# A token mixture stage of all experts, replaced by route, expert and combine stages

## The chip, the cores and the metric

The kernel runs on one core of a Trainium2 chip. The metric is the device time of one execution in microseconds (us). Three runs of the kernel before took 2645.03, 2646.47 and 2651.49 us; the median, 2646.47, is the time before. The engines are TensorE (PE in the profile, its weight loads PEld), VectorE (DVE), ScalarE (ACT), GpSimd (POOL) and SyncE (SP). SP does no arithmetic here; it issues DMAs. POOL issues the indirect ones.

## The reference

The input is 3000 tokens of 640 numbers (8 x 750 rows of 320, joined in pairs). Three blocks follow each other: a token mixture, a linear attention, and a second mixture (feed-forward). Only the first is changed:

```python
nx = _ln(xk.reshape(-1, d * K), ln_pre_g, ln_pre_b)        # 3000 x 640
shared = _swiglu(nx, shared_w12, shared_w3)                # 640 -> 2 x 128 -> 512
logits = nx @ router_w.T + router_b                        # 8 experts
probs = jax.nn.softmax(logits, -1)
w, idx = jax.lax.top_k(probs, TOPK)                        # TOPK = 2
w = w / (jnp.sum(w, -1, keepdims=True) + 1e-20)
combine = jnp.sum(jax.nn.one_hot(idx, E, dtype=nx.dtype) * w[..., None], axis=1)
hid = jnp.einsum('td,efd->tef', nx, experts_w12)
gate, val = jnp.split(hid, 2, axis=-1)
act = jax.nn.silu(gate) * val
eo = jnp.einsum('teh,eoh->teo', act, experts_w3)
routed = jnp.einsum('teo,te->to', eo, combine)
out = _ln(shared + routed, ln_post_g, ln_post_b)           # 3000 x 512
```

The reference computes every expert for every token and weights six of the eight with zero.

## The kernel before

`build` (L1910) calls five phases one after the other, with a barrier of all engines between them: `moe_phase` with the tag "tok" (the token mixture), `kv_phase` and `query_phase` (the attention), `moe_phase` with the tag "ffn", `expert_phase` ("ex") and `combine_phase` ("cb"). Names in the profile begin with these tags.

The 3000 tokens are 24 tiles of 125, taken three at a time: 8 blocks of 375. Every product is in three matmuls, since each operand is split into a high and a low part (`three`, L74: L76, L77 and L78).

The token stage is dense. Its nine chunks are the eight experts and the shared one, each with 128 hidden numbers; for each block all nine run. A chunk is a gate and an up product over five slices of the 640 numbers (2 x 5 x 3 = 30 matmuls of 376 columns, `tok_gu`), SiLU on ACT, the product and its split on DVE and ACT, and the down product for three tiles (9 matmuls of 512 columns, `tok_dn`). DVE adds each result, times the token's weight for that expert, to the block's sum (L743 and L747). The expert weights come in once, in the first block, and stay. SP loads x block by block (L305, L321, L339); POOL stores the normalised sums (L393).

The feed-forward mixture is routed already. Its `moe_phase` computes the shared expert, stores the normalised tokens and the ids of each expert's tokens (POOL scatters, L387; SP stores and loads at L318, L339, L328). `expert_phase` works in units of 256 tokens of one expert: SP streams the unit's weights with a block number held in a register (L1587 to L1596), POOL loads its ids (L1630) and gathers its tokens (L1639), TensorE transposes and multiplies. `combine_phase` gathers two rows for each token (L1887) and adds them (L1896).

## Time and profile before

| | us |
|---|---|
| median of the runs (2645.03 to 2651.49) | 2646.47 |
| span of the profiled execution | 2649.2 |
| TensorE busy in it | 2238.7 (85%) |
| DVE busy | 1548.3 (58%) |
| ACT busy | 932.7 (35%) |
| POOL busy | 254.4 (10%) |
| token stage, start to the next phase's first DMA | 636.81 |

The profiled execution's own time is its span. The stages follow each other behind barriers, so the busy shares are averages over stages with different limits, and each stage is read by itself. TensorE's clock is granted at one of two levels; the column for it gives 1.00 for the full 2.4 GHz and 0.50 for 1.2 GHz.

### The profile page before, as it was taken

To read this page: it belongs to the slowest core of one execution; us is meant where nothing else is said; L and a number is where in the kernel's file an instruction comes from. 1 tells how busy PE (TensorE), PEld (TensorE's weight loads), DVE (VectorE), ACT (ScalarE), POOL (GpSimd) and SP (SyncE) were. 2 spreads that over 40 slices of the span, in tenths; PEclk is the share of its full clock that TensorE was granted. 3 is DMA by queue.
4 is the path that set the end of the run, shared out by engine and by line. 5 is a ranking of instruction groups with operands and counts; after the bars stand their busy time and mean duration, and the time that the engine had idled before them with its cause. 6 is when DMAs were issued, how large, how long until landed. Compare 5 with 4: busy or idle time off the path is not lost. (4 is left out here: it accounts for less than half of the span.)

```text
span 2649.2 us, 38045 instructions
## 1 busy us (share of the span) xinstructions
PE 2238.7 (85%) x13126; PEld 2020.8 (76%) x13126; DVE 1548.3 (58%) x3518; ACT 932.7 (35%) x1736; POOL 254.4 (10%) x311
## 2 busy tenths in 40 slices
PE   4999999992899599999999993766789499999950
PEld 3899989992687499999999992656678489999940
DVE  4666667663776465555555553545556566666634
ACT  3333323320443343333333331322223156666620
POOL 0000000000001000000000000111112122221135
PEclk9999999996899799999999997888899799999975
DMA  4200000002232421110111003211110167777736
GB/s 118 75 27 27 27 27 10 7 10 84 91 129 103 133 82 55 56 52 6 56 55 55 2 13 105 77 51 45 38 35 13 62 215 236 243 240 236 236 114 204
DMA packets 116578, 228.53 MB, mean 86 GB/s; under 512 B 23924, under 2 KB 40996, under 8 KB 116436
## 3 DMA queue, kind: packets, MB, share of 16 engines
q1 hardware_dynamic: 76580, 145.82, 16.6%
q0 software_dynamic: 32272, 58.49, 7.3%
q10 hardware_dynamic: 7584, 22.40, 2.5%
q8 instruction: 80, 1.31, 0.2%
q14 instruction: 62, 0.51, 0.1%
HBM read 168.99 MB, written 57.53 MB: 86 GB/s over the span
## 5 line engine op out<-in xcount | busy, mean ns | idle before, releaser
L76 PE MATMUL tok_gu<-tok_x_hi,tok_w_hi 128*128 128x376 f32 x720 | 243.7, 338 | 0.0
L78 PE MATMUL tok_gu<-tok_x_hi,tok_w_lo 128*128 128x376 f32 x720 | 240.0, 333 | 0.0
L77 PE MATMUL tok_gu<-tok_x_lo,tok_w_hi 128*128 128x376 f32 x720 | 239.6, 333 | 0.0
L76 PE MATMUL ex_gu<-ex_x_hi,ex_w_hi 128*128 128x256 f32 x744 | 210.8, 283 | 3.8 <-issue 3.8
L78 PE MATMUL ex_gu<-ex_x_hi,ex_w_lo 128*128 128x256 f32 x744 | 210.8, 283 | 0.0
L77 PE MATMUL ex_gu<-ex_x_lo,ex_w_hi 128*128 128x256 f32 x744 | 210.1, 282 | 0.0
L76 PE MATMUL q_qp<-q_x_hi,q_wq_hi 128*128 128x376 f32 x512 | 172.1, 336 | 36.5 <-DVE q_wq_lo L1432 34.8
L78 PE MATMUL q_qp<-q_x_hi,q_wq_lo 128*128 128x376 f32 x512 | 172.3, 337 | 0.0
L77 PE MATMUL q_qp<-q_x_lo,q_wq_hi 128*128 128x376 f32 x512 | 172.0, 336 | 0.0
L1410 ACT ACTIVATE q_rel<-q_qp,q_bias 128x376 f32<-128x376 f32 x128 | 73.6, 575 | 263.5 <-PE q_qp L78 263.5
L76 PE MATMUL q_wp<-q_wo_hi,q_a_hi 128*125 128x512 f32 x384 | 161.2, 420 | 0.1
L1444 DVE TENSOR_SCALAR q_ex<-q_qp,q_bias 128x376 f32<-128x376 f32 x128 | 77.8, 608 | 138.2 <-ACT q_rel L1410 137.7
L78 PE MATMUL q_wp<-q_wo_hi,q_a_lo 128*125 128x512 f32 x384 | 151.7, 395 | 0.0
L77 PE MATMUL q_wp<-q_wo_lo,q_a_hi 128*125 128x512 f32 x384 | 151.6, 395 | 0.0
L76 PE MATMUL ffn_gu<-ffn_x_hi,ffn_w_hi 128*128 128x376 f32 (+1 forms) x384 | 137.5, 358 | 4.1 <-DVE rt_next L704 4.1
L76 PEld LDWEIGHTS ex_gu<-ex_x_hi,ex_w_hi 128*128 128x128 f32 x744 | 135.4, 182 | 5.8 <-issue 4.4
L552 ACT ACTIVATE tok_sil<-tok_gu 128x375 f32<-128x375 f32 x72 | 34.8, 483 | 295.0 <-PE tok_gu L78 295.0
L76 PEld LDWEIGHTS tok_gu<-tok_x_hi,tok_w_hi 128*128 128x128 f32 x720 | 135.2, 188 | 1.7
L77 PEld LDWEIGHTS ex_gu<-ex_x_lo,ex_w_hi 128*128 128x128 f32 x744 | 135.5, 182 | 1.2
L77 PEld LDWEIGHTS tok_gu<-tok_x_lo,tok_w_hi 128*128 128x128 f32 x720 | 135.2, 188 | 0.9
L78 PEld LDWEIGHTS ex_gu<-ex_x_hi,ex_w_lo 128*128 128x128 f32 x744 | 135.5, 182 | 0.0
L78 PEld LDWEIGHTS tok_gu<-tok_x_hi,tok_w_lo 128*128 128x128 f32 x720 | 135.3, 188 | 0.0
(323 smaller groups left out, 6016.4 us busy)
## 6 DMA issues: line engine op xcount, KB each, us to landing
ex_w_raw<-ffn_w SPq DMA_DIRECT2D x31, 1408.0 KB
ex_w_raw<-ffn_w SPq DMA_DIRECT2D x31, 512.0 KB
y<-ex_y ACTq DMA_DIRECT2D x31, 512.0 KB, 3.1
tok_xn<-x SPq DMA_DIRECT2D x8, 937.5 KB
xT_hi<-kv_x_hi POOLq DMA_DIRECT2D x8, 752.0 KB
xT_lo<-kv_x_lo POOLq DMA_DIRECT2D x8, 752.0 KB
q_x_hi<-xT_hi SPq DMA_DIRECT2D x8, 752.0 KB
q_x_lo<-xT_lo SPq DMA_DIRECT2D x8, 752.0 KB
```

The costliest lines, as they stand in the source:

```text
L76: eng.matmul(out, w_hi, x_hi, start=first, stop=False)
L77: eng.matmul(out, w_hi, x_lo, start=False, stop=False)
L78: return eng.matmul(out, w_lo, x_hi, start=False, stop=last)
L552: a.activation(sil[0:h, npar, 0:N], gu[0:h, npar, 0, 0:N], ACT.Silu).then_inc(sil_done, 1)
L1410: nc.scalar.activation(rel[:, z, :], qp[:, z, 0:BN], ACT.Relu, bias=bias[:, h:h + 1]).then_inc(rel_done, 1)
L1444: nc.vector.tensor_scalar(ex[:, z, :], qp[:, z, 0:BN], bias[:, h:h + 1], 0.0, ALU.add, ALU.min).then_inc(mn_done, 1)
```

## The change

The dense token stage gives way to three phases; everything from `kv_phase` on is as it was.

`tok_route_phase` ("tr_") goes over the same 8 blocks of 375 tokens. It normalises them and stores them to HBM (`tok_xn`), computes router logits and the shared expert alone, and stores its result (`tok_shared`). For two blocks at a time (6 tiles) DVE takes softmax, the two best experts and their weights, some 24 small operations (`choose`); TensorE counts each token's rank among its expert's tokens; DVE makes a slot of it; POOL scatters a pair (token id, weight) of 8 bytes to it, 12 scatters for two blocks. All weights of the nine experts are split into high and low parts, one chunk a block, and stay in SBUF for the next phase.

`tok_expert_phase` ("te_") works in units of 128 tokens of one expert, 54 units, two to a step, 27 steps. `unit_tables` first makes, for each unit, its expert and its block of ids. SP loads ids and weights of a unit by a block number read into a register; POOL gathers the tokens by the ids; TensorE transposes them, ACT applies the layer norm's scale and shift, both split them; TensorE reads the unit's expert into a register, twice a unit, and picks the weights with it. DVE multiplies by the token's weight, which it reads from the tile that holds the ids, and SP stores the result. The ring for gathered tokens has 3 places, that for ids and weights 4.

`tok_combine_phase` ("tc_") gathers each token's two rows on POOL, loads the shared result on SP, adds the three on DVE, normalises and stores blocks of 750 KB.

```diff
+TU = 128
+TNU = (2 * T + E * (TU - 1)) // TU
+TMAXC = -(-T // TU)
+TREGION = TMAXC * TU
+TSLOTS = E * TREGION + TU
...
+def tok_route_phase(nc, x_src, w1, w2, router, router_b, ln_g, ln_b, ident_dram, upper_dram, wts, routes, xn_d, ids_d,
+                    shared_d):
...
+            for b in range(B):
+                par = b % 2
+                if b + 2 < B:
+                    sp.wait_ge(tr_full, (b + 1) * KT1)
+                    sp.wait_ge(xn_out[par], 16 * (b // 2 + 1))
+                    sp.dma_start(xn[:, par], rows(x_src, b + 2)).then_inc(x_in[par], 16)
+                    sp.wait_ge(xn_done, (b + 3) * BT)
+                    sp.dma_start(rows(xn_d, b + 2), xn[:, par]).then_inc(xn_out[par], 16)
+                if b + 2 < E + 1:
+                    weights(b + 2)
...
+            for q in range(B // 2):
+                pool.wait_ge(slots_done, q + 1)
+                if q:
+                    pool.wait_ge(summed, q)
+                nc.gpsimd.tensor_tensor(small[:, 0:1], small[:, 1:2], small[:, 1:2], ALU.add).then_inc(summed, 1)
+                for r in range(2):
+                    for t in range(q * PAIR, (q + 1) * PAIR):
+                        pool.indirect_dma_start(ids_d, bass.IndirectOffsetOnAxis(ap=slots[:, r, t:t + 1], axis=0),
+                                                idw[:, r, t, :], None).then_inc(ids_out, 16)
+            pool.wait_ge(ids_out, 16 * 2 * NT)
...
+            def shared_half(b, half):
+                if half == 0:
+                    pe.wait_ge(xlo_done, (b + 1) * KT1)
+                if half == 0 and b:
+                    pe.wait_ge(h_done, b)
+                for k in range(KT1):
+                    mm = three(pe, gu[:, half, 0:BN], w1_hi[:, E, k, half * P:(half + 1) * P],
+                               w1_lo[:, E, k, half * P:(half + 1) * P], x_hi[:, b % 2, k, :], x_lo[:, b % 2, k, :],
+                               k == 0, k == KT1 - 1)
+                if half:
+                    mm.then_inc(gu_full, 1)
...
+                if b % 2:
+                    softmax(b // 2)
+                if b + 2 < B:
+                    statistics(b + 2)
+                if b % 2:
+                    choose(b // 2)
+                if b + 2 < B:
+                    normalise(b + 2)
+                split_w(b + 1)
...
+def tok_expert_phase(nc, xn_d, ids_d, y_d, wts, routes, ln_g, ln_b, ident_dram):
+    NS = TNU // 2
+    XR, IR = 3, 4
...
+            def load_ids(i):
+                if i >= IR:
+                    sp.wait_ge(y_done, 2 * (i - IR + 1))
+                for j in range(2):
+                    u = sp.value_load(ublk_i[0:1, 2 * i + j:2 * i + j + 1], min_val=0, max_val=E * TMAXC)
+                    sp.dma_start(idw[:, i % IR, j, :], ids_d[bass.ds(u * TU, TU), :]).then_inc(idw_in[i % IR], 16)
+            for i in range(IR):
+                load_ids(i)
+            for i in range(NS):
+                sp.wait_ge(y_done, 2 * (i + 1))
+                sp.dma_start(y_d[2 * i * TU:2 * (i + 1) * TU, :].rearrange("(j p) d -> p j d", p=TU),
+                             y[:, i % 2]).then_inc(y_out[i % 2], 16)
+                if i + IR < NS:
+                    load_ids(i + IR)
...
+            for i in range(NS):
+                if i >= XR:
+                    pool.wait_ge(tr_full, 3 * (i - XR + 1))
+                pool.wait_ge(idw_in[i % IR], 32 * (i // IR + 1))
+                if i:
+                    pool.wait_ge(fenced, i)
+                nc.gpsimd.tensor_tensor(fence[:, 0:1], fence[:, 1:2], fence[:, 1:2], ALU.add).then_inc(fenced, 1)
+                for j in range(2):
+                    pool.indirect_dma_start(xg[:, i % XR, j, :], None, xn_d,
+                                            bass.IndirectOffsetOnAxis(ap=idw[:, i % IR, j, 0:1], axis=0))\
+                        .then_inc(x_in[i % XR], 16)
...
+            def transposes(i):
+                pe.wait_ge(x_in[i % XR], 32 * (i // XR + 1))
+                for g, ks in enumerate(GROUPS):
+                    if i:
+                        pe.wait_ge(xf_done, KT1 * (i - 1) + ks[-1] + 1)
+                    for z, k in enumerate(ks):
+                        for j in range(2):
+                            c = (2 * z + j) * TU
+                            mm = pe.transpose(tp[:, g, c:c + TU], xg[:, i % XR, j, k * P:(k + 1) * P], ident[:])
+                    mm.then_inc(tr_full, 1)
...
+                for j in range(2):
+                    e = pe.value_load(uexp_i[0:1, 2 * i + j:2 * i + j + 1], min_val=0, max_val=E - 1)
+                    out = gu[:, i % 2, j].rearrange("p h n -> p (h n)")
+                    for k in range(KT1):
+                        tk = slice(j * TU, (j + 1) * TU)
+                        hi = w1_hi[:, bass.ds(e, 1), k, :].squeeze(1)
+                        lo = w1_lo[:, bass.ds(e, 1), k, :].squeeze(1)
+                        mm = three(pe, out, x_hi[:, i % 2, k, tk], x_lo[:, i % 2, k, tk], hi, lo, k == 0, k == KT1 - 1)
+                mm.then_inc(gu_full, 1)
...
+            def down(i):
+                pe.wait_ge(hlo_done, i + 1)
+                for j in range(2):
+                    if i:
+                        pe.wait_ge(y_done, 2 * (i - 1) + j + 1)
+                    e = pe.value_load(uexp_i[0:1, 2 * i + j:2 * i + j + 1], min_val=0, max_val=E - 1)
+                    tk = slice(j * TU, (j + 1) * TU)
+                    three(pe, dn[:, j, :], h_hi[:, i % 2, tk], h_lo[:, i % 2, tk],
+                          w2_hi[:, bass.ds(e, 1), :].squeeze(1), w2_lo[:, bass.ds(e, 1), :].squeeze(1), True,
+                          True).then_inc(dn_full, 1)
+            pe.wait_ge(const_in, 48)
+            pe.wait_ge(table_done, 1)
+            transposes(0)
+            transposes(1)
+            for i in range(NS):
+                gate_up(i)
+                if i + 2 < NS:
+                    transposes(i + 2)
+                if i:
+                    down(i - 1)
+                turn(i)
+            down(NS - 1)
...
+            def keep(i):
+                if i >= 2:
+                    dve.wait_ge(y_out[i % 2], 16 * (i // 2))
+                for j in range(2):
+                    dve.wait_ge(dn_full, 2 * i + j + 1)
+                    v.tensor_scalar(y[:, i % 2, j, :], dn[:, j, :], idw[:, i % IR, j, 1:2].bitcast(F32), None,
+                                    ALU.mult).then_inc(y_done, 1)
+            split_x(0)
+            split_x(1)
+            for i in range(NS):
+                dve.wait_ge(sil_done, i + 1)
+                if i >= 2:
+                    dve.wait_ge(ht_full, i - 1)
+                v.tensor_tensor(hid[:, i % 2], sil[:, i % 2], gu[:, i % 2, :, 1, :], ALU.mult).then_inc(hid_done, 1)
+                if i:
+                    keep(i - 1)
+                dve.wait_ge(hhi_done, i + 1)
+                v.tensor_tensor(h_lo[:, i % 2], ht[:, 0:256], h_hi[:, i % 2].bitcast(F32),
+                                ALU.subtract).then_inc(hlo_done, 1)
+                if i + 2 < NS:
+                    split_x(i + 2)
+            keep(NS - 1)
...
+def tok_combine_phase(nc, y_d, shared_d, post_g, post_b, routes, dst):
+    R = 4
...
+            for i in range(NT):
+                if i >= R:
+                    sp.wait_ge(added, 2 * (i - R + 1))
+                sp.dma_start(base[:, i % R, :], shared_d[i * TP:(i + 1) * TP, :]).then_inc(b_in[i % R], 16)
+        @block.gpsimd
+        def _(pool):
+            for i in range(NT):
+                if i >= R:
+                    pool.wait_ge(added, 2 * (i - R + 1))
+                for r in range(2):
+                    pool.indirect_dma_start(ys[:, i % R, r, :], None, y_d,
+                                            bass.IndirectOffsetOnAxis(ap=routes["row"][:, r, i:i + 1], axis=0))\
+                        .then_inc(y_in[i % R], 16)
...
+            def combine(b):
+                if b >= 2:
+                    dve.wait_ge(stored, 16 * (b - 1))
+                for t in range(BT):
+                    i, s = b * BT + t, (b % 2) * BT + t
+                    dve.wait_ge(b_in[i % R], 16 * (i // R + 1))
+                    dve.wait_ge(y_in[i % R], 32 * (i // R + 1))
+                    v.tensor_tensor(h[:, s, :], base[:, i % R, :], ys[:, i % R, 0, :], ALU.add).then_inc(added, 1)
+                    dve.wait_ge(added, 2 * i + 1)
+                    v.tensor_tensor(h[:, s, :], h[:, s, :], ys[:, i % R, 1, :], ALU.add).then_inc(added, 1)
...
-    moe_phase(nc, x, lambda c, half: tok_w1[c][:, half * P:(half + 1) * P], lambda c: tok_w2[c],
-              [P] * tok_w1.shape[0], tok_router, tok_router_b, ln_pre_g, ln_pre_b, ln_post_g, ln_post_b, ident, h1,
-              "tok")
+    tok_xn = scratch("tok_xn", (T, K1), F32)
+    tok_ids = scratch("tok_ids", (TSLOTS, 2), I32)
+    tok_shared = scratch("tok_shared", (T, D), F32)
+    tok_y = scratch("tok_y", (TNU * TU, D), F32)
+    with ExitStack() as ctx:
+        routes = {
+            "count": ctx.enter_context(nc.sbuf_tensor("tk_count", [TP, E], F32)),
+            "slot_f": ctx.enter_context(nc.sbuf_tensor("tk_slot_f", [TP, 2, NT], F32)),
+            "row": ctx.enter_context(nc.sbuf_tensor("tk_row", [TP, 2, NT], I32)),
+        }
+        with ExitStack() as held:
+            wts = (held.enter_context(nc.sbuf_tensor("tk_w1_hi", [P, E + 1, KT1, 256], F32R)),
+                   held.enter_context(nc.sbuf_tensor("tk_w1_lo", [P, E + 1, KT1, 256], F32R)),
+                   held.enter_context(nc.sbuf_tensor("tk_w2_hi", [P, E + 1, D], F32R)),
+                   held.enter_context(nc.sbuf_tensor("tk_w2_lo", [P, E + 1, D], F32R)))
+            tok_route_phase(nc, x, tok_w1, tok_w2, tok_router, tok_router_b, ln_pre_g, ln_pre_b, ident, upper, wts,
+                            routes, tok_xn, tok_ids, tok_shared)
+            tok_expert_phase(nc, tok_xn, tok_ids, tok_y, wts, routes, ln_pre_g, ln_pre_b, ident)
+        tok_combine_phase(nc, tok_y, tok_shared, ln_post_g, ln_post_b, routes, h1)
     kv_phase(nc, h1, wk, wv, bk, bv, ident, xT_hi, xT_lo, kv_hi, kv_lo)
```

On TensorE the dense stage stood as follows at the turn from a chunk's gate/up products to its down products (`tok_gu` and `tok_dn` in PSUM, `tok_x` the tokens, `tok_w` the weights, `tok_h` the hidden rows):

```order
L77 MATMUL tok_gu<-tok_x_lo,tok_w_hi 128x376
L78 MATMUL tok_gu<-tok_x_hi,tok_w_lo 128x376
L76 MATMUL tok_dn<-tok_w_hi,tok_h_hi 125x512
L77 MATMUL tok_dn<-tok_w_lo,tok_h_hi 125x512
L78 MATMUL tok_dn<-tok_w_hi,tok_h_lo 125x512
```

In the new expert stage the end of a step's gate/up products, the transposes of the step two ahead, and the down products of the step before stand in this row:

```order
L77 MATMUL te_gu<-tk_w_lo,te_x_hi 128x256
L78 MATMUL te_gu<-tk_w_hi,te_x_lo 128x256
L1516 MATMUL te_tp<-te_ident,te_xg 128x128 x10
L1546 TENSOR_LOAD te_uexp_i
L1546 ISA x2
L76 ISA
L76 MATMUL te_dn<-tk_w_hi,te_h_hi 128x512
L77 REGISTER_ALU
L77 MATMUL te_dn<-tk_w_lo,te_h_hi 128x512
L78 MATMUL te_dn<-tk_w_hi,te_h_lo 128x512
```

There are register loads and address work between matmuls that had none, and the transposes of a later step stand ahead of the down products of an earlier one.

On SP's queue the token stage loaded x and the weights and stored nothing:

```order
L321 DMA tok_xn<-x 125x3x640
L312 DMA tok_raw<-tok_w 128x5x128 x2
L312 DMA tok_raw<-tok_w 128x512
L339 DMA tok_xn<-x 125x3x640
L312 DMA tok_raw<-tok_w 128x5x128 x2
```

In the route stage, from the loop's first block on, `tr_xn` is the block in SBUF, `tok_xn` its copy in HBM and `tr_raw` a weight chunk:

```order
L1012 DMA tr_xn<-x 125x3x640
L1014 DMA tok_xn<-tr_xn 125x3x640
L992 DMA tr_raw<-tok_w 128x5x256
L993 DMA tr_raw<-tok_w 128x512
L1012 DMA tr_xn<-x 125x3x640
```

A load of x now stands behind a store of the block before it and a chunk of weights.

In the expert stage SP's loop, from the last ids that are loaded ahead to the first that are loaded in the loop, is this (`te_idw` holds ids and weights, `te_ublk_i` the block numbers, `te_y` the results):

```order
L1471 DMA te_idw<-tok_ids 128x2
L1477 DMA tok_y<-te_y 128x2x512
L1470 TENSOR_LOAD te_ublk_i
L1470 ISA x2
L1471 ISA
L1471 DMA te_idw<-tok_ids 128x2
```

The ids of a later step stand behind the store of a result, each load with a register load of its own ahead of it.

## Rows read from the trace of the kernel before

**Rows 1.** Stage table: stretch, length; PE, PEld, DVE, ACT, POOL busy; clock; DMA share; GB/s.

```profile
100.00:170.00 70.00, 69.84 (x384) 64.08 (x383) 48.51 (x118) 22.61 (x39) 0.00 (x0) 1.00 0.09 31
```

**Rows 2.** TensorE in the dense token stage: start, length, line, operation, out<-in, shape.

```profile
298.58 0.33 PE L77 MATMUL tok_gu<-tok_x_lo,tok_w_hi 128*128 128x376 f32 x1
...
298.93 0.40 PE L76 MATMUL tok_dn<-tok_w_hi,tok_h_hi 128*125 128x512 f32 x1
299.16 0.39 PE L77 MATMUL tok_dn<-tok_w_lo,tok_h_hi 128*125 128x512 f32 x1
```

**Rows 3.** All engines at the start of the attention's first phase.

```profile
636.81 0.26 SPq L957 DMA_DIRECT2D kv_h_in<-h  x1
```

**Rows 4.** TensorE in the expert phase after the feed-forward router.

```profile
2289.77 0.28 PE L78 MATMUL ex_gu<-ex_x_hi,ex_w_lo 128*128 128x256 f32 x1
2289.89 0.28 PE L76 MATMUL ex_gu<-ex_x_hi,ex_w_hi 128*128 128x256 f32 x1
...
2297.71 1.04 PE L1656 MATMUL ex_tp<-ex_ident,ex_xg 128*128 128x128 f32 x8
```

**Rows 5.** Start of that expert phase, all engines: tables, ids, gather, weight loads.

```profile
2100.70 0.17 DVE L1824 TENSOR_TENSOR ex_count<-rt_next,ex_starts 125x8 f32<-125x8 f32 x1 [12.07 <-POOL ex_fence L1621]
...
2106.08 0.16 DVE L1854 SCALAR_TENSOR_TENSOR ex_shift<-ex_units,ex_starts 125x8 f32<-125x8 f32 x1
...
2107.83 0.61 POOL L1630 DMA_DIRECT2D ex_ids<-ids  x1 [7.16 <-issue]
...
2108.33 0.35 SPq L1596 DMA_DIRECT2D ex_w_raw<-ffn_w  x1
2109.46 0.38 SPq L1590 DMA_DIRECT2D ex_w_raw<-ffn_w  x1
...
2113.34 0.18 POOL L1637 TENSOR_TENSOR ex_fence<-ex_fence 1x1 f32<-1x1 f32 x1 [4.90 <-DMA ex_ids<-ids]
...
2115.01 0.95 POOL L1639 DMA_INDIRECT ex_xg<-xn,ex_ids  x1 [0.30 <-issue]
```

**Rows 6.** DMA issues: count, KB each, median us to landing.

```profile
ex_ids<-ids POOLq DMA_DIRECT2D x31, 1.0 KB, 2.8
```

**Rows 7.** The gathers of that phase (tile ex_xg).

```profile
DMA to landing us min/median/max: 3.3/3.7/6.9
```

**Rows 8.** Groups of the dense token stage: count, busy us, mean ns, idle.

```profile
L743 DVE TENSOR_SCALAR tok_acc<-tok_dn,tok_comb 125x512 f32<-125x512 f32 x21 | 14.4, 743 | 0.0
L782 DVE TENSOR_TENSOR tok_acc<-tok_acc,tok_post 125x512 f32<-125x512 f32 x20 | 13.9, 693 | 0.7
...
L763 DVE BATCH_NORM_STATS2 tok_post_st<-tok_acc 125x6 f32<-125x512 f32 x21 | 13.1, 679 | 0.0
```

**Rows 9.** Same table, attention's first phase: TensorE idle, then working again.

```profile
690.00:693.00 3.00, 0.00 (x0) 0.00 (x0) 2.30 (x5) 2.42 (x5) 0.00 (x0) 1.00 0.05 20
695.00:696.00 1.00, 1.00 (x4) 0.80 (x3) 0.70 (x6) 0.19 (x1) 0.00 (x0) 0.50 0.00 0
```

**Rows 10.** The same table while one copy of 125 rows runs.

```profile
376.00:380.00 4.00, 3.83 (x20) 2.98 (x19) 2.65 (x5) 1.97 (x4) 0.00 (x0) 1.00 0.32 129
```

**Rows 11.** Feed-forward's shared stage: a load on SP's queue, and DVE's first use.

```profile
1828.48 0.50 SPq L339 DMA_DIRECT2D ffn_xn<-h  x1
...
1851.44 0.69 DVE L602 BATCH_NORM_STATS2 ffn_st<-ffn_xn 125x6 f32<-125x512 f32 x1 [18.67 <-DMA ffn_xn<-h]
```

**Rows 12.** DVE at the start of the kernel.

```profile
15.13 2.46 DVE L602 BATCH_NORM_STATS2 tok_st<-tok_xn 125x6 f32<-125x320 f32 x6 [13.96 <-DMA tok_xn<-x]
...
19.46 1.66 DVE L618 TENSOR_SCALAR tok_xn<-tok_xn,tok_mv,tok_rs 125x640 f32<-125x640 f32 x3
```

**Rows 13.** POOL, the last scatter of the feed-forward router.

```profile
2089.87 1.18 POOL L387 DMA_INDIRECT ids<-ffn_tids,ffn_slots  x1 [0.30 <-issue]
```

**Rows 14.** Final combine, its first gather and DVE's last two products.

```profile
2555.50 1.22 POOL L1887 DMA_INDIRECT cb_y<-y,rt_row  x1 [50.58 <-PEq L1872]
...
2642.70 1.54 DVE L1896 SCALAR_TENSOR_TENSOR rt_base<-cb_y,rt_weight,rt_base 125x512 f32<-125x512 f32 x2 [0.73 <-DMA cb_y<-y,rt_row]
```

More of the change, by code:

```diff
@@ new lines, in unit_tables @@
+def unit_tables(link, v, dve, count, thr, uiota, unit, maxc, nu, region, tiles, slot_f, row, table_done):
+    over, units, uinc, uge, uexp, ublk, shift, starts, in_region, rowf, uexp_i, ublk_i = tiles
+    link(v.tensor_tensor(over[:], count[:].unsqueeze(2).broadcast_to((TP, E, maxc)),
+                         thr[:].unsqueeze(1).broadcast_to((TP, E, maxc)), ALU.is_gt))
+    link(v.tensor_reduce(units[:], over[:], AX.X, ALU.add))
+    usrc, step, uz = units[:], 1, 0
+    while step < E:
+        link(v.tensor_copy(uinc[:, uz, 0:step], usrc[:, 0:step]))
+        link(v.tensor_tensor(uinc[:, uz, step:E], usrc[:, step:E], usrc[:, 0:E - step], ALU.add))
+        usrc, step, uz = uinc[:, uz], step * 2, 1 - uz
+    link(v.tensor_tensor(uge[:], usrc.unsqueeze(1).broadcast_to((TP, nu, E)),
+                         uiota[:].unsqueeze(2).broadcast_to((TP, nu, E)), ALU.is_le))
+    link(v.tensor_reduce(uexp[:], uge[:], AX.X, ALU.add))
+    link(v.scalar_tensor_tensor(out=ublk[:], in0=uexp[:], scalar=float(maxc), in1=uiota[:], op0=ALU.mult, op1=ALU.add))
+    link(v.tensor_tensor(uge[:], uge[:], units[:].unsqueeze(1).broadcast_to((TP, nu, E)), ALU.mult))
+    link(v.tensor_tensor(units[:], usrc, units[:], ALU.subtract))
+    link(v.tensor_scalar(uexp[:], uexp[:], float(E - 1), None, ALU.min))
+    v.tensor_copy(uexp_i[:], uexp[:]).then_inc(table_done, 1)
+    dve.wait_ge(table_done, 1)
+    link(v.tensor_reduce(uexp[:], uge[:], AX.X, ALU.add))
+    link(v.tensor_tensor(ublk[:], ublk[:], uexp[:], ALU.subtract))
+    link(v.tensor_scalar(ublk[:], ublk[:], float(E * maxc), None, ALU.min))
+    v.tensor_copy(ublk_i[:], ublk[:]).then_inc(table_done, 1)
+    link(v.scalar_tensor_tensor(out=shift[:], in0=units[:], scalar=-float(unit), in1=starts[:], op0=ALU.mult,
+                                op1=ALU.add))
+    link(v.tensor_tensor(in_region[:], starts[:].unsqueeze(1).broadcast_to((TP, 2 * NT, E)),
+                         slot_f.unsqueeze(2).broadcast_to((TP, 2 * NT, E)), ALU.is_le))
+    link(v.tensor_tensor(in_region[:, :, 1:E], in_region[:, :, 1:E],
+                         shift[:, 1:E].unsqueeze(1).broadcast_to((TP, 2 * NT, E - 1)), ALU.mult))
+    link(v.tensor_reduce(rowf[:], in_region[:, :, 1:E], AX.X, ALU.max))
+    link(v.tensor_tensor(rowf[:], slot_f, rowf[:], ALU.subtract))
+    link(v.tensor_copy(row, rowf[:]))
```

614 lines of the change are left out of this document (added).

## The prediction

> **What bounds the kernel now.** I read the stage table first, then TensorE's own rows, then the end of the stage. In the dense token stage TensorE is busy 69.84 of 70 us at clock 1.00, with DMA at 0.09 [rows 1]. So the stage is as long as its matmuls: a chunk is 30 gate/up matmuls, one every 0.17 us, and 9 down matmuls, one every 0.23 us [rows 2], 7.2 us in all; 72 chunks give 520 us, transposes and router the rest up to about 570, and with start and drain the next phase starts at 636.8 us [rows 3]. Nothing behind that point changes, so the forecast is 2649.2 - 636.8 + (the three new stages). What happens on an engine that now idles is of no use as a price: the new stages are bound by something else, and the traces of the later phases, which already route, gather and combine, show what those things cost.
>
> **Matmuls removed and added.** The route stage keeps one chunk in nine: 30 + 9 matmuls, 15 narrow router ones and 15 transposes, about 11.5 us a block, 92 us for 8 blocks. The expert stage has 27 steps of two units. A step is 30 matmuls of 256 columns at 0.119, 6 of 512 at 0.23 and 10 + 2 transposes at 0.1 [rows 2, 4], 3.6 + 1.4 + 1.2 = 6.2 us; 167 us for 27. TensorE falls from 570 to about 260 us. Were TensorE still the bound, this would be a gain of over 250 us. The question is what holds the steps apart.
>
> **Expert stage: a ring that closes on itself.** The ids/weights ring has four places. Place i is free when DVE has written y(i), because DVE reads the weight out of the same tile. SP's loop waits for that, stores y(i), reads two block numbers into registers and only then loads the ids of step i+4; POOL gathers by them; TensorE runs the transposes of step i+4 in its iteration i+2, ahead of down(i+1), on which y(i+1) hangs. So from y(i) to y(i+1) there is a closed chain with no slack, and every step costs its whole length L. Term by term:
> - SP, from y(i) done to the second ids issue. Between two issues of the phase that does the same now, a register load and its address work take 2109.46 - 2108.33 - 0.35 = 0.78 us, an issue 0.38 [rows 5]. Wake-up and store 0.4, then 2 x (0.78 + 0.38): 2.7, less what is already under way, 2.5.
> - ids land: median 2.8 from issue, the first 5.5 [rows 5, 6]; a queue of SP's own rather than POOL's, so 2.4.
> - POOL: ids landed to second gather issued, 2115.01 - 2113.34 = 1.7 [rows 5]; 1.8.
> - gather to landing: 3.3 least, 3.7 median, 6.9 longest [rows 7]; 3.6.
> - TensorE: 10 transposes 1.0, 6 down matmuls 1.4, a register load that nothing covers because the engine has just waited, 0.5 to 0.8 (SP's 0.78 is the nearest row): 2.9 at full clock.
> - DVE's second scaling, 0.74 [rows 8], 0.9 with its wake-up.
>
> The sum is 14.1. What TensorE does in such a gap is seen in the next phase: after 3 us of nothing the matmuls that follow run at 0.50, the lower of the two clocks, 1.2 GHz [rows 9]. In a step of 14 us with 6 us of work the gap is longer than that each time, so I take 4.6 rather than 2.9 for this term (the matmuls at 0.2 and 0.4, less what comes back as the clock rises), and L is 15.8. Ends: 13.5 (all landings at their least, clock full) and 18.5 (register loads exposed twice more, gathers at 5 us). ACT's eight and DVE's five operations a step lie beside the chain.
>
> Around the 27 steps: tables from 2100.70 to 2106.08, the first ids from 2107.83 to 2113.34 and the first gathers [rows 5] show some 18 us before anything reaches TensorE; two affines, splits and the first gate/up add 20, so 38 us ahead. The chain binds 23 times. Four steps, the last store and the barrier add 24. 62 + 23 x 15.8 = 425 us (13.5: 372; 18.5: 487).
>
> **Route stage.** Its compute is not the bound: a block is 11.5 us of TensorE and about 15 each of ACT and DVE (an estimate: five affines and as many splits on each, half a microsecond or more apiece, beside them the split of a weight chunk, the hidden rows, statistics, and three copies out); with the links between the engines I estimate 21.5. But SP's queue stores xn(b+2) when it is ready, then loads a weight chunk, then x(b+3), and DVE cannot begin block b+3 without it. A copy of 125 rows moves 129 GB/s at a DMA share of 0.32 [rows 10]. The same pattern is in the shared-expert stage that follows attention: a load issued at 1828.48, behind a store of equal size, reaches DVE at 1851.44, 23 us later [rows 11], with 2.25 MB of 125-row copies under way; the four such loads took 18 to 23. Here the 125-row copies are 0.96 + 0.96 + 0.75 MB, 2.7, the weight chunk beside them: I take 24. From landing to xn ready is 6.0 us (15.13 to 19.46 + 1.66) [rows 12], and every second block puts the choice of experts in between, 24 small operations at 0.22 (25 from 2100.70 to 2106.08 [rows 5]), 5.5. So 24 + 6.0 + 2.7 = 33 us a block. First load in the loop at 36, xn(2) at 59, five periods to 224. Then the last block's work, choice, ranks and slots 31; then twelve scatters of the last pair at 1.18 + 0.30, 18 us, with landing and barrier near 6 (after the last scatter at 2089.87 the next phase's first operation stands at 2100.70) [rows 5, 13]. 280 us. Ends: 235 if the copies hide fully and only the links count, 305 if copies reach 28.
>
> **Combine stage.** The nearest is the final combine: 48 gathers and 6.1 MB of stores, 2555.50 to 2644.2, 89 us [rows 14]. The new one has the same gathers and stores, and loads 6.1 MB of shared results besides. DVE has two adds at 0.7, statistics 0.68, two passes of 0.75 to 0.8 and the Newton steps, 3.7 a tile, 98 us in all [rows 8, 14]. If the loads hid, the stage would be DVE's 98 and some start, 105; if they add to the copies of before, 6.1 MB at 129 GB/s is 47 us [rows 10], 136. DVE in the old stage already waited for gathers rather than work [rows 14], so I stand near the upper end, 130.
>
> The share of 0.32 in [rows 10] is 5 of 16 engines. The Trainium skill (DMA: Bandwidth & Descriptors, "Why a DMA increments its semaphore by 16 and not by 1") says that a copy is spread over the largest number of engines up to 16 that divides its outer dimension, for 125 rows five, and the trace agrees at 0.32. By that rule base loads and stores of the combine stage share the same five engines and cannot overlap, which gives the 136; were they free to use all sixteen, the 105.
>
> **Sum.** 280 + 425 + 130 = 835 us in place of 636.8, +198: 2847 by the profiled execution, which lies 2.7 above the median of the runs (2646.47), so 2845.
>
> **The rivals.** (a) The ring does not bind, the gathers run ahead, and TensorE sets the step: 6.2 us, or up to 9.3 if its four register loads a step are exposed at SP's 0.78. The expert stage is then 45 + 27 x 6.2 = 212, or 296. With 280 and 130 that gives 2632 at 6.2, faster than before; with the short ends 235 and 105 it gives 2562; at 9.3 it is 2716. It needs y(i) to be done more than one step before the transposes of step i+4; speaking for it is only that TensorE has 6 us of work; against it stands the program order, in which y(i+1) is behind those transposes. It decides at L = 7.2, where 280 + 62 + 23 L + 130 meets 636.8; that is less than what the two landings and the issues alone take, 2.5 + 2.4 + 1.8 + 3.6 = 10.3. The Trainium skill (DMA: Bandwidth & Descriptors, "Latency and other measured facts") gives a register load a floor of about 600 ns, by which I estimate the step at 8.6; no row here shows one on TensorE, and SP's 0.78, address work included, agrees.
> (b) The short ends together: L 13.5, route 235, combine 105: 712, 2722. Every price is a row's least value; slower still.
> (c) The long ends: register loads exposed on SP and TensorE, gathers at 5 us, L 18.5 with route 290 and combine 140: 917, 2927.
> (d) The route stage hides its copies (235) while the ring binds as forecast: 790, 2800.
> (e) The change does not do what it says: TensorE's work does not fall, because 54 units of 128 are nearly as much as all experts. The count excludes it: 54 x 128 = 6912 rows against 24000, and the units are straight in the instruction order.
>
> **How the numbers follow.** The forecast 2845 with its neighbours (d), within 2780 to 2890, 0.52; (b)'s side 0.18; (c)'s side 0.22; (a) 0.07, of which 0.04 faster, 0.01 within 0.3% (about what a measurement of this kernel can tell from no change) and 0.02 slower; (e) 0.01, slower. Faster 0.04, same 0.01, slower 0.95. The range 2720 to 2945 runs from (b) to a little beyond (c) and leaves out less than 2 in 10.
>
> **What would show it.** Right: in the expert stage the two-unit pattern repeats every 14 to 18 us, TensorE is busy well under half of each step, its idle time ends on the gather, POOL's fence waits for the ids load and SP for DVE's y; the clock falls to 0.50 within the steps. In the route stage DVE's first statistics of a block wait 5 to 12 us for the x load; in the combine stage DVE waits on DMA. Wrong: steps of 6 to 9 us with TensorE dense, which is (a); the ring's wait showing as slack; or TensorE waiting for its own register loads, with gathers long landed.

## The result and the profile after

The changed kernel takes 2961.72 us (median, 2954.21 to 2964.99) against 2646.68 us before: the ratio is 1.1182, 95% interval 1.1162 to 1.1201. The forecast was 2845, with a range of 2720 to 2945. The direction was right; the loss is 315 us rather than 198, and the time lies 17 us above the range.

The profiled execution spans 2959.7 us. The stages end where the next one's first DMA stands:

| stage | forecast, us | measured, us | from the starts of |
|---|---|---|---|
| route | 280 | 317.0 | 0, 317.03 |
| expert | 425 | 429.2 | 317.03, 746.26 |
| combine | 130 | 194.4 | 746.26, 940.65 |
| together (before: 636.8) | 835 | 940.7 | |
| all that follows (before: 2012.4) | 2012 | 2019.0 | |

So the missing 112 us are 37 in the route stage, 64 in the combine stage, 4 in the expert stage and 7 behind them. Of these 7, 6 lie in the feed-forward router's stage, which no edit touches: it took 488 us before, 495 here, and 486 to 495 in the ten runs below that leave it alone, so it is a difference between executions. The route stage, too, took 3 to 7 us less in five of the six runs below that leave it as it is.

The table of stretches, one from each of the three stages (busy time of TensorE, its weight loads, DVE, ACT and POOL, then the granted clock, the DMA share, which is the mean busy share of the core's 16 DMA engines, and GB/s), answers [rows 1]:

```profile
100.00:150.00 50.00, 30.61 (x144) 25.40 (x142) 17.45 (x46) 20.96 (x35) 14.80 (x13) 0.74 0.36 109
500.00:550.00 50.00, 28.16 (x166) 25.65 (x165) 13.18 (x19) 14.51 (x26) 6.30 (x9) 0.76 0.24 74
800.00:850.00 50.00, 0.00 (x0) 0.00 (x0) 24.72 (x51) 0.41 (x2) 15.72 (x12) 0.50 0.45 128
```

Where TensorE was busy for 69.84 of 70 us, no engine is busy for more than 62% of any of these stretches. The time is in waits. The list of waits (engine and operation, what it waited for, us in all, times, longest) names one for each stage:

```profile
PE te_tp L1516 <- DMA te_xg<-tok_xn,te_idw: 215.6, 24, 42.8
...
DVE tr_st L1234 <- DMA tr_xn<-x: 86.7, 7, 15.4
...
DVE tc_h L1717 <- DMA h<-tc_h: 60.9, 6, 11.5
```

**Expert stage.** One turn of the ring, from one y to the next, in the order of time:

```profile
501.49 0.38 SPq L1477 DMA_DIRECT2D tok_y<-te_y  x1
...
502.63 1.69 SPq L1471 DMA_DIRECT2D te_idw<-tok_ids  x2
...
505.83 0.18 POOL L1500 TENSOR_TENSOR te_fence<-te_fence 1x1 f32<-1x1 f32 x1 [12.32 <-issue]
...
507.74 0.96 POOL L1502 DMA_INDIRECT te_xg<-tok_xn,te_idw  x1 [0.30 <-issue]
...
516.82 0.75 DVE L1621 TENSOR_SCALAR te_y<-te_dn,te_idw 128x512 f32<-128x512 f32 x1 [0.46 <-PE te_dn L78]
...
517.59 0.38 SPq L1477 DMA_DIRECT2D tok_y<-te_y  x1
```

and TensorE's part between the fourth and the fifth row:

```profile
511.82 2.39 PE L1516 MATMUL te_tp<-te_ident,te_xg 128*128 128x128 f32 x10 [7.37 <-DMA te_xg<-tok_xn,te_idw]
513.87 0.77 PE L76 MATMUL te_dn<-tk_w_hi,te_h_hi 128*128 x1
```

From store to store 16.1 us; the 23 such distances read from the trace lie between 15.2 and 17.1. Each row follows from the one above it, which is what "closed" meant: SP's store waits for DVE's y (340.7 us in 27 waits over the stage), TensorE for the gather, DVE for the down products. For POOL's fence the profile names no releaser ("issue"); in the program it waits there for the ids.

While TensorE waits, its granted clock falls from 1.00 to 0.50, and the transposes and down products behind the gap run at 0.50 (columns as in the table of stretches):

```profile
502.00:504.00 2.00, 2.00 (x19) 2.00 (x18) 1.49 (x1) 0.47 (x1) 0.00 (x0) 1.00 0.73 263
...
508.00:510.00 2.00, 0.00 (x0) 0.00 (x0) 0.00 (x0) 0.00 (x0) 0.70 (x1) 0.50 0.74 187
...
512.00:514.00 2.00, 2.00 (x11) 2.00 (x11) 0.00 (x0) 1.02 (x3) 0.00 (x0) 0.50 0.00 0
```

**Route stage.** On SP, the store of a block, the last of its two weight loads and the next load of x; on DVE the first use of that x:

```profile
57.70 0.25 SPq L1014 DMA_DIRECT2D tok_xn<-tr_xn  x1
...
59.70 10.57 SPq L993 DMA_DIRECT2D tr_raw<-tok_w  x1
70.37 0.80 SPq L1012 DMA_DIRECT2D tr_xn<-x  x1
```

```profile
85.93 2.46 DVE L1234 BATCH_NORM_STATS2 tr_st<-tr_xn 125x6 f32<-125x320 f32 x6 [13.29 <-DMA tr_xn<-x]
```

The store is issued at 57.70, x is there at 85.93: 28.2 us. It is the pattern of [rows 11], longer. In the loop's five periods it is 27.9 to 30.2 us, whether the load stands 12.7 us behind the store, as here, or 4.6, as in the next period (98.84 to 103.44). So the 10.57 us for which SP is held at the weights do not show in it. The same columns for this stretch:

```profile
57.00:86.00 29.00, 15.55 (x72) 12.90 (x72) 7.03 (x15) 11.29 (x17) 0.00 (x0) 0.68 0.37 125
```

At 125 GB/s that is 3.6 MB, what the 2.7 MB of 125-row copies and the 0.9 MB of the weight chunk come to.

**Combine stage.** The store of a block on ACT's queue and what DVE does next:

```profile
815.26 0.28 ACTq L1698 DMA_DIRECT2D h<-tc_h  x1
824.91 0.69 DVE L1717 TENSOR_TENSOR tc_h<-tc_base,tc_ys 125x512 f32<-125x512 f32 x1 [9.68 <-DMA h<-tc_h]
...
837.16 0.27 ACTq L1698 DMA_DIRECT2D h<-tc_h  x1
848.64 0.69 DVE L1717 TENSOR_TENSOR tc_h<-tc_base,tc_ys 125x512 f32<-125x512 f32 x1 [11.51 <-DMA h<-tc_h]
```

DVE's next adds go into the place of the block that it has just finished. It stands still until that block's store has landed, and the store is issued only when DVE has finished the block. So compute and store follow one another, about 22 us a block.

### The profile page after: what moved, and what is told of

Its sections match the earlier page's. It is cut to its first block and busy times, and to the rows that moved or that the text cites. A ratio compares the mean times of both kernels' runs of the same rounds, so it can differ in the third digit from the quotient of the medians.

```text
span 2959.7 us, 36449 instructions
## 1 busy us (share of the span) xinstructions
PE 2030.5 (69%) x11944; PEld 1819.9 (61%) x11944; DVE 1459.2 (49%) x3257; ACT 975.6 (33%) x1817; POOL 418.8 (14%) x490
## 5 line engine op out<-in xcount | busy, mean ns | idle before, releaser
L1516 PE MATMUL te_tp<-te_ident,te_xg 128*128 128x128 f32 x270 | 62.4, 414 | 215.7 <-DMA te_xg<-tok_xn,te_idw 215.6
L1516 PEld LDWEIGHTS te_tp<-te_ident,te_xg 128*128 128x128 f32 x270 | 52.1, 218 | 220.9 <-DMA te_xg<-tok_xn,te_idw 178.0
L1893 PE MATMUL kv_tp<-kv_ident,kv_xn 125*128 125x125 f32 x96 | 14.7, 293 | 223.3 <-DMA kv_bias<-bv 221.0
L1621 DVE TENSOR_SCALAR te_y<-te_dn,te_idw 128x512 f32<-128x512 f32 x54 | 39.9, 750 | 248.2 <-PE te_dn L78 247.6
L1893 PEld LDWEIGHTS kv_tp<-kv_ident,kv_xn 125*128 125x128 f32 x96 | 11.5, 150 | 228.3 <-DMA kv_bias<-bv 221.5
L1574 ACT ACTIVATE te_xf<-te_tp,te_gb 128x256 f32<-128x256 f32 x135 | 64.5, 565 | 240.6 <-PE te_tp L1516 189.7
L77 PE MATMUL ffn_gu<-ffn_x_lo,ffn_w_hi 128*128 128x376 f32 (+1 forms) x384 | 133.1, 347 | 0.0
```

The lines of the kernel that those rows point to most:

```text
L77: eng.matmul(out, w_hi, x_lo, start=False, stop=False)
L1516: mm = pe.transpose(tp[:, g, c:c + TU], xg[:, i % XR, j, k * P:(k + 1) * P], ident[:])
L1574: a.activation(xf[:, i % 2, k, :], tp[:, k // 2, (k % 2) * 256:(k % 2) * 256 + 256], ACT.Identity, bias=gb[:, 1, k:k + 1], scale=gb[:, 0, ...
L1621: v.tensor_scalar(y[:, i % 2, j, :], dn[:, j, :], idw[:, i % IR, j, 1:2].bitcast(F32), None, ALU.mult).then_inc(y_done, 1)
L1893: mm = pe.transpose(tp[:, k % 2, i * TP:(i + 1) * TP], xn[:, par, i, k * P:(k + 1) * P], ident[0:TP, 0:TP])
```

## The experiments

The theory after the result: three waits, each closed by a buffer ring or by an engine's order, make the stages long. In the expert stage it is the ring of ids, as forecast; in the route stage the slow copies of 125 rows and SP's order, which holds the load of x back; in the combine stage the ring of two blocks, with the same slow copies behind it. The rivals were that TensorE or the gathers set the step whatever the ring, that compute sets the route stage, and that the copies alone set the combine stage. The length of a stage below is read in each trace between the first DMAs of neighbouring phases; for route and expert stage the boundary is the load of `te_gb` (317.42 in the changed kernel), 0.4 us behind the first. Every run but the last two is a single execution; by this boundary the route stage, where it is unchanged, took 310.5 to 317.4 us, so a difference of a few us is not read.

### Eight places in the ring of ids

```diff
-    XR, IR = 3, 4
+    XR, IR = 3, 8
```

> The changed kernel with a ring of eight places for ids and weights in place of four, nothing else. Theory A (the ring closes on itself: y done, store, ids, gather, transposes, down, y done is 16.1 us a step in the trace): with eight places the ids of a step are loaded four steps earlier, the chain no longer binds, and a step is TensorE's own work, 6.2 us, or up to 9.3 with its register loads exposed. The expert stage goes from 429 to between 215 and 300 us and the time from 2962 to 2750 to 2835. Theory B (gathers or TensorE's register loads set the step whatever the ring): steps stay near 16 us, time 2940 to 2965.

2726.45 us; the expert stage is 207.5 us (312.66 to 520.11), against 428.8. The stage table in the middle of it:

```profile
440.00:450.00 10.00, 10.00 (x73) 8.91 (x71) 5.73 (x9) 7.70 (x15) 4.21 (x6) 1.00 0.60 167
```

A step is 6.4 to 6.6 us, TensorE is busy throughout at full clock, and its wait for gathers is gone but for the first (42.0 us, once, at the start). Theory A holds; the stage lies 7.5 us and the time 24 us below its ranges. The four register loads of a step cost little while TensorE has work queued: 6.5 is 0.3 above the forecast's sum of its matmuls, and the first gate/up matmul behind a register load lasts 0.38 us in the trace where its neighbours last 0.28. The gathers and the issue work are the same in both runs; only the ring differs.

### Five places

```diff
-    XR, IR = 3, 4
+    XR, IR = 3, 5
```

> The changed kernel with five places in the ring in place of four. Theory A: the same chain of 16 us now leads from y(i) to y(i+2), so that two steps share it: 8 us a step, about 8 x 23 + 62 = 246 us for the expert stage, time about 2780, within 30 us of the run with eight places or above it. Theory B: near 16 us a step, time 2940 to 2965.

2780.1 us, as expected; the expert stage is 257.0 us (312.37 to 569.32). The distances between stores come in pairs, 6.3 and 10.5 us for the most part, about 17 for two: one chain for two steps. One place in the ring is worth 172 us, the next three 50.

### The down products ahead of the transposes

```diff
-                if i + 2 < NS:
-                    transposes(i + 2)
                 if i:
                     down(i - 1)
+                if i + 2 < NS:
+                    transposes(i + 2)
                 turn(i)
```

> The changed kernel with four places in the ring, as it was, and TensorE's order changed: the down products of a step ahead of the transposes of the step after next. Theory A (the chain closes because those transposes stand ahead of the down products on which the next y hangs): y(i+1) no longer waits for the gather that y(i) released; two steps share one chain of 16 us, as with five places: 8 to 9 us a step, expert stage 245 to 265 us, time 2770 to 2795. Theory B (the number of places alone counts, the order does not): 16 us a step, 2940 to 2965.

2835.96 us; the expert stage is 303.1 us (317.34 to 620.43). The order counts, which theory B denied, but the size was wrong by nearly 40 us. SP's stores of y show why:

```profile
445.51 0.38 SPq L1477 DMA_DIRECT2D tok_y<-te_y  x1
...
459.51 0.38 SPq L1477 DMA_DIRECT2D tok_y<-te_y  x1
...
466.17 0.38 SPq L1477 DMA_DIRECT2D tok_y<-te_y  x1
```

14.0 and 6.7 us by turns, 20.7 for two steps. The chain now leads from y(i) to y(i+2), but between the transposes that it releases and the down products that end it there stands a whole step of TensorE's own work, the next gate/up products, and that is in the chain too. I had shared the old chain between two steps and not walked the new one.

### Useless work in TensorE's gap

```diff
                 gate_up(i)
+                for _ in range(60):
+                    pe.transpose(gu[:, (i + 1) % 2, 0, 0, :], ident[:], ident[:])
                 if i + 2 < NS:
                     transposes(i + 2)
```

> The changed kernel with 60 useless transposes a step on TensorE between the gate/up products and the transposes that wait for the gather, where the trace shows it idle for 7 us. Theory A (the idle time drops the granted clock to 0.50 and the transposes and down products behind it take 2 us longer): the clock stays at 1.00, the term falls from 5 to 3 us and a step from 16.1 to between 13.8 and 14.6, expert stage 365 to 395 us, time 2895 to 2930, although TensorE has more to do. Theory B (the clock is not part of the chain, or the useless work itself delays the transposes): the step stays at 16 us or grows, time 2955 to 3000.

2935.08 us; the expert stage is 406.8 us (314.03 to 720.78), 22 less than without the useless work. TensorE's rows of one step, the useless transposes and then the ones that wait for the gather:

```profile
452.67 6.71 PE L1559 MATMUL te_gu<-te_ident 128*128 128x128 f32 x60
...
460.07 1.31 PE L1516 MATMUL te_tp<-te_ident,te_xg 128*128 128x128 f32 x10 [0.69 <-DMA te_xg<-tok_xn,te_idw]
```

```profile
460.00:462.00 2.00, 1.93 (x14) 1.66 (x15) 0.00 (x0) 1.23 (x3) 0.00 (x0) 1.00 0.00 0
```

The ten transposes take 1.31 us in place of 2.39, the granted clock is 1.00 in each of the eight stretches of 2 us from 448 to 464, and a step is 13.7 to 14.8 us, within theory A's 13.8 to 14.6 for nearly all. The stage misses its expected 365 to 395 because the steps at both ends, which the ring does not bind, pay the 6.7 us in full: the first store stands 50.7 us behind the stage's start rather than 39.0, and the last four steps, from the first of their stores to the end of the stage, take 32.1 us rather than 19.6. So the half clock behind the gap is worth 2 us of the 16.1: the term that the prediction raised from 2.9 to 4.6.

### Copies of 112 and 13 rows in place of 125, in the route stage

```diff
+def cut(eng, out, src, sem):
+    for a, b in ((0, 112), (112, TP)):
+        eng.dma_start(out[a:b], src[a:b]).then_inc(sem, 16)
...
-                    sp.dma_start(xn[:, par], rows(x_src, b + 2)).then_inc(x_in[par], 16)
+                    cut(sp, xn[:, par], rows(x_src, b + 2), x_in[par])
```

The stores of the normalised blocks and of the shared results are cut alike, and the waits count 32 in place of 16.

> The changed kernel with each copy of 125 rows of the route stage (load of x, store of the normalised block, store of the shared result) cut into one of 112 rows and one of 13, on the same queues in the same order. Theory B (these copies are slow because a copy of 125 rows runs at a DMA share of 0.32 and 129 GB/s, and they are what the stage waits for): a share well above 0.4 while they run, DVE's wait of 13 us for x shrinks to under 4 us, a block takes 24 to 30 us in place of 38.7, the route stage 317 becomes 230 to 265, time 2880 to 2915. Theory A (SP's order alone holds the load back): the load is still issued late but is short if B holds; if A alone holds, the copies take as long as before and the time stays at 2950 to 2965.

2884.85 us; the route stage is 247.7 us, against 310.5 in the run beside it in which it is unchanged. While such copies run:

```profile
55.00:60.00 5.00, 5.00 (x32) 4.03 (x31) 1.10 (x2) 3.57 (x6) 0.00 (x0) 1.00 1.01 259
```

The share is 1.01 and the rate 259 GB/s, in place of 0.37 and 125 in the changed kernel's row from 57 to 86; the weight chunk's loads are in both. DVE's waits for x fall from 86.7 us in all to 19.0, the longest to 7.7, which is more than the 4 expected. Theory B holds: the load is still issued behind the store and the weights, and it matters much less.

### One row further: 113 and 12

```diff
-    for a, b in ((0, 112), (112, TP)):
+    for a, b in ((0, 113), (113, TP)):
```

> The run with cut copies in the route stage, with the cut one row further: 113 and 12 rows in place of 112 and 13. Theory A (a copy is spread over the largest number of DMA engines up to 16 that divides its rows: 113 is prime, so one): the copies of 113 rows take five times as long as those of 125 did, DMA share under 0.15 while they run, a block takes 70 us or more, the route stage 500 us or more, time above 3100. Theory B (two smaller copies side by side are what helped): no difference from the run with 112 and 13, 2875 to 2900.

3533.23 us; the route stage is 890 us. With everything else waiting, the stage table of this run shows

```profile
110.00:120.00 10.00, 0.00 (x0) 0.00 (x0) 0.00 (x0) 0.00 (x0) 0.00 (x0) 0.50 0.06 26
```

a share of 0.06, one engine in sixteen, at 26 GB/s. That two smaller copies side by side are what helped is excluded: it is the number of rows. By the Trainium skill (DMA: Bandwidth & Descriptors, "Why a DMA increments its semaphore by 16 and not by 1") a copy is spread over the largest number of engines up to 16 that divides its rows, 16 for 112, 5 for 125, 1 for 113; the shares of 1.01, 0.32 and 0.06 agree.

### The stores of normalised blocks on ACT's queue

```diff
-                    sp.wait_ge(xn_done, (b + 3) * BT)
-                    sp.dma_start(rows(xn_d, b + 2), xn[:, par]).then_inc(xn_out[par], 16)
...
+                    if b:
+                        act.wait_ge(xn_done, (b + 2) * BT)
+                        act.dma_start(rows(xn_d, b + 1), xn[:, (b + 1) % 2]).then_inc(xn_out[(b + 1) % 2], 16)
```

> The changed kernel with the stores of the normalised blocks in the route stage issued by ACT in place of SP, nothing else. SP then no longer waits for a block to be normalised before it issues the next load of x. Theory A (SP's order holds the load back): the load is a block ahead and hidden; a block takes 24 to 28 us in place of 38.7, the route stage 317 becomes 240 to 260, time 2885 to 2905. Theory B (the copies of 125 rows, 2.7 MB a block at 129 GB/s, are the bound in whatever order): a block still takes 28 to 34 us, the route stage 270 to 295, time 2915 to 2940. Theory C (compute links are the bound): no change, 2950 to 2965.

2905.37 us; the route stage is 269.9 us, against 311 to 313 in the three runs beside it in which it is unchanged. This falls between the theories: the time is A's upper end, the stage B's lower end. Four of eight blocks still wait for x, 41.7 us in all in place of 86.7. SP's order did hold the load back, and behind it stand the slow copies; the order alone gains 42 us, the cut alone 63, and both together (below) 74.

### Three blocks in the combine stage

```diff
-        h = sb("h", [TP, 2 * BT, D])
+        h = sb("h", [TP, 3 * BT, D])
...
-                if b >= 2:
-                    dve.wait_ge(stored, 16 * (b - 1))
+                if b >= 3:
+                    dve.wait_ge(stored[b % 3], 16 * (b // 3))
```

Each place has a semaphore of its own here.

> The changed kernel with three places for normalised blocks in the combine stage in place of two, nothing else. Theory A (DVE's first add of a block waits 10 to 11 us for the store of two blocks before, which was issued only just ahead of it): that wait goes, and the stage falls from 194 us to between DVE's own work of some 100 us with start and end, 115, and what the copies allow, 136: time 2882 to 2905. Theory B (the 125-row copies of base and result, 12.3 MB, and the gathers are the bound whatever the ring): the stage stays above 170 us, time 2935 to 2965.

2908.84 us; the stage is 155.6 us (739.99 to 895.63), 39 less, and between the two theories. Some of the wait is left, 18.1 us in three waits in place of 60.9 in six:

```profile
784.86 0.31 ACTq L1698 DMA_DIRECT2D h<-tc_h  x1
...
797.03 0.28 ACTq L1698 DMA_DIRECT2D h<-tc_h  x1
804.36 0.69 DVE L1718 TENSOR_TENSOR tc_h<-tc_base,tc_ys 125x512 f32<-125x512 f32 x1 [7.36 <-DMA h<-tc_h]
```

With three places DVE waits here for the store issued at 784.86, which takes 19.5 us; the next store is issued before it has landed. That the copies slow each other down is the likely reason; this run does not separate it, but with three places and cut copies together (below) no wait for a store is left. DVE waits for gathers for another 34 us, 18 of them before the first add of the stage.

### Copies of 112 and 13 rows in the combine stage

The ring of two stays; base loads and result stores are cut with `cut` as above.

> The changed kernel with the base loads and result stores of the combine stage cut into 112 and 13 rows, the ring of two blocks as it was. If the copies' rate is what keeps DVE waiting, the store it waits for lands after 4 to 5 us in place of 10 to 11, and the stage falls from 194 to 140 to 155 us, time 2910 to 2925. If the wait is for something else than the rate, it stays at 180 to 194, time 2945 to 2965.

2912.04 us; the stage is 156.1 us (742.07 to 898.20). It is a fraction above the expected 140 to 155. DVE still waits for each store, six times, but 30.0 us in all and 5.8 at most, in place of 60.9 and 11.5. The wait is the ring's doing and half of its length is the copies' rate. The last store of the stage runs with nothing beside it; here is a stretch of it in the changed kernel, then in this run:

```profile
934.00:939.00 5.00, 0.00 (x0) 0.00 (x0) 0.00 (x0) 0.00 (x0) 0.00 (x0) 0.50 0.33 128
```

```profile
894.00:896.00 2.00, 0.00 (x0) 0.00 (x0) 0.00 (x0) 0.00 (x0) 0.00 (x0) 0.50 0.97 295
```

The share is three times as high, the rate 2.3 times.

### All four repairs

Eight places, ACT's queue, cut copies in both stages, three blocks.

> Eight places in the ids ring, three blocks in the combine stage, the stores of normalised blocks on ACT's queue, and all copies of 125 rows of the route and combine stages cut into 112 and 13. If the three causes are the ring, the copies and the two queue orders, the stages are 215 to 240 (route), 207 (expert) and 110 to 125 (combine), 532 to 572 us together, and the time is 2540 to 2590, faster than the kernel before by 2 to 4 per cent. If one cause is misread, one stage stays long: route at 269 or more, combine at 155 or more, and the time is 2600 to 2660.

2578.33 us (2576.41 to 2580.66) against 2640.36 for the kernel before on the same chip: 0.9762, 95% interval 0.9745 to 0.9778, faster than both kernels. The stages are 236.5, 207.3 and 126.2 us; the last is 1 us above its range. What is left there is DVE's own work:

```profile
480.00:520.00 40.00, 0.00 (x0) 0.00 (x0) 37.63 (x78) 0.61 (x3) 25.40 (x20) 0.50 0.95 241
```

### The same cut in a stage that the change left alone

In `moe_phase` for the feed-forward mixture and in `combine_phase`:

```diff
-                sp.dma_start(xn[:, u % 2], rows(x_src, u)).then_inc(x_in[u % 2], 16)
+                cut(sp, xn[:, u % 2], rows(x_src, u), x_in[u % 2])
...
-                act.dma_start(dst[i * TP:(i + 1) * TP, :], base[:, i, :]).then_inc(stored, 16)
+                cut(act, dst[i * TP:(i + 1) * TP, :], base[:, i, :], stored)
```

> The run with all four repairs, and besides it the same cut into 112 and 13 rows for the copies of the feed-forward router's stage (load of h, store of the normalised block, second load of h) and for the result stores of the final combine, stages that the change left as they were. If the rate of 125-row copies is also what DVE waits for there (92 us in the trace of before, in six waits, with TensorE waiting 63 us behind it), that stage falls from 488 us by 40 to 70 us and the final combine by 0 to 10, and the time from 2578 to between 2500 and 2540. If those waits are for the order on SP's queue and not for the rate, the stage falls by less than 20 us and the time is above 2555.

2530.02 us (2525.84 to 2533.28) against 2647.96 before on the same chip: 0.9553, 95% interval 0.9536 to 0.957. The feed-forward router's stage is 444.5 us (1543.44 to 1987.94) in place of 486.6 in the run with four repairs, the final combine some 6 less; stage and time lie within what was expected if the rate counts. DVE's idle time ahead of its statistics there, in this run:

```profile
  DMA ffn_xn<-h: 60.7, 5
```

and in the run with the four repairs alone:

```profile
  DMA ffn_xn<-h: 90.4, 6
```

The rate is part of that wait and no more than a third; what the remaining 60.7 us are was not tried.

## Why the prediction was right or wrong, point by point

**The direction and the ring: right.** TensorE's matmuls fell as counted (1296 in the expert stage, 27 steps of 48), and the time rose. TensorE was busy for 359 us of the three stages in place of 568, not the 260 that the forecast named: that figure is the work at full clock, and the granted clock was 0.71 in the route stage and 0.73 in the expert stage. The chain was named link by link and has its forecast length: L 15.8, measured 16.1. By terms, forecast and measured: y to the second ids issue 2.5 and 2.5 (501.45 to 504.0); ids landing 2.4 and 1.8; POOL 1.8 and 1.9; gather landing 3.6 and 4.1; TensorE 4.6 and 4.8; DVE 0.9 and 1.0. The stage came out at 429 rather than 425. That the program order closes the chain is shown by the runs with eight and five places and with the order changed; that the half clock is in it, by the useless transposes.

**The route stage: the right mechanism, two terms too small.** The forecast had a block's period as 24 + 6.0 + 2.7 = 33 us. Measured are 28.5 for the copies (27.9 to 30.2 in the five periods), 6.0 from landing to ready, and for the choice of experts 6.9 us rather than 5.5, in three of the five periods (periods of 41.1, 33.9, 41.1, 36.2 and 41.2 us). Five periods took 193.5 us, not 165. The term of 24 was scaled from four loads of 18 to 23 us with the weight chunk left out, because I took it to run beside them; its 0.9 MB are among the 3.6 MB that moved at 125 GB/s in the stretch shown. How much of the 4.5 us is the chunk's was not tried. The forecast's own upper end, with copies at 28, was 305. The last block's chain is the other 9 us: 40 from its normalised block to its slots, where I put 31. The start (57.7 against 59) and the tail (25.4 against 24) were right, the tail by luck in part: the rows named for its last 6 us give 9.7, and it measured 4.8.

**The combine stage: the step that failed.** The forecast weighed DVE's work (98; 24 tiles at its 3.7 are 89, and 94.0 were measured) against the copies (136) and took 130. It had no term for the wait that the change adds in so many words, DVE's wait for the store of two blocks before. The prediction asked what the copies allow if they run beside DVE's work; with a ring of two blocks, and the adds of a block standing right behind the last pass of the block that frees its place, they do not run beside it. Six waits of 10 us make 60.9 us, and the stage is 64 above the forecast; DVE's other waits there, 29.7 us, are about what lay between the 98 and the 130. The run with three blocks and the run with cut copies each take 38 to 39 us of it away, both together 68. The landing time itself was in the rows, 6 us at 129 GB/s for 750 KB [rows 10] and the other copies beside it; it was not put on the path. With this error alone the time would have been about 2925, with the route stage's alone about 2897, both inside the range.

**The rivals.** (a), TensorE setting the step, is what the kernel becomes with eight places, 6.5 us a step with the register loads nearly hidden: the forecast of 6.2 for that case nearly holds, the 8.6 and 9.3 with the loads exposed do not. As forecast, it does not hold for the change itself. (c), the long ends together, was nearest in time at 2927, and for another reason: its L of 18.5 did not occur. (d), copies that hide, is excluded by DVE's 86.7 us. (e) is excluded by TensorE's work, 359 us in place of 568.

**The range.** It treated the combine stage as lying between two overlaps, 105 and 140. The serial case was in the diff and not among the bounds: six stores at 6 us, the row's price for 750 KB, add 36 to the 140 of (c), which becomes 2963, and an upper end drawn from that would have held the time.

**The signs.** Steps of 15.2 to 17.1 us, TensorE's wait for the gather, SP's for y, the clock at 0.50 and DVE's wait on DMA in the combine stage came as named. TensorE was busy for 229 of the 429 us of the expert stage, not well under half, since the work behind the gap runs at half the clock; and DVE's waits for x in the loop's five periods were 13.1 to 15.4 us, not 5 to 12, which is the route stage's term again.

## What to carry to other kernels

For every ring of buffers, write down the chain that frees a place and ask whether the next use of it stands in the same engine's order ahead of what ends the chain; if it does, each turn costs the chain's whole length, however idle the engines are, and one more place can be worth more than any faster instruction (172 us here). A wait for a store whose issue stands right ahead of it in the same order is a serial term, not an overlap. And look at the number of rows of a copy before its bytes: with nothing beside it a store ran at 128 GB/s as one copy of 125 rows and at 295 as 112 and 13, and in the route stage a copy of 113 rows ran at 26.

## What the runs showed of the hardware

One row more in the larger part of a cut copy took the rate from 259 to 26 GB/s, from a DMA share of 1.01 to one of 0.06. Sixty useless transposes in a gap made each step 2 us shorter, because the granted clock stayed at 1.00 through a wait in which it otherwise fell to 0.50. And register loads on TensorE, four a step, cost about 0.3 us a step together where its queue was full, although one with its address work takes 0.78 us between two issues on SP [rows 5].
